# Item features in 128-partition transfers of 16 rows a packet, put in order as they leave PSUM

**Profile.** How to read it: one execution, slowest core, us unless ns; L and a number is a source line. 1 busy time by engine, 2 the same in 40 slices (tenths; PEclk the granted TensorE clock), 3 DMA queues, 4 the chain that set the end, 5 groups by cost and what they waited for, 6 DMA issues and landing times.

```text
span 1790.1 us, 23828 instructions
## 1 busy us (share of the span) xinstructions
PE 1668.9 (93%) x6278; PEld 1059.1 (59%) x6278; DVE 1525.4 (85%) x2512; ACT 598.5 (33%) x549; POOL 1233.3 (69%) x1115
## 2 busy tenths in 40 slices
PE   5899999999999999999999999999997599999960
PEld 5555555555555555555555555555565478888850
DVE  2778898998998998998998998998988678888855
ACT  2322222222222222222222222222222288888850
POOL 0476568678678678678778768768777447787870
PEclk9999999999999999999999999999998599999995
DMA  9999999999999999999999999999976732222218
GB/s 211 298 316 325 324 314 318 325 316 326 327 304 335 318 322 329 330 310 330 328 317 325 328 317 324 332 315 316 337 224 198 181 89 83 81 83 80 83 58 349
DMA packets 346818, 479.90 MB, mean 268 GB/s; under 512 B 34233, under 2 KB 337937, under 8 KB 346001
## 3 DMA queue, kind: packets, MB, share of 16 engines
q1 hardware_dynamic: 204816, 250.33, 47.6%
q10 hardware_dynamic: 130880, 206.22, 35.1%
q0 software_dynamic: 11072, 22.76, 3.8%
HBM read 443.84 MB, written 35.37 MB: 268 GB/s over the span
## 4 chain that ended last, share of the span: by engine, by line
PE 63%; DVE 15%; issue 7%; POOL 7%; DMA 4%; SPq 3%; DVEq 0%; ACT 0%; POOLq 0%; ACTq 0%
PE bank L824 31%; DVE adjT L994 8%; PE bank L928 6%; PE bank L916 6%; PE bank L837 5%; PE bank L832 5%; PE bank L834 5%; POOL y_slots L776 2%; DVE xn L982 2%; POOL adj_rest L705 2%; PE bank L419 2%; SPq L410 2%; DMA y_far<-y_slots 2%; POOL expert_regions L714 2%; PE bank L425 1%
## 5 line engine op out<-in xcount | busy, mean ns | idle before, releaser
L994 DVE STREAM_TRANSPOSE adjT<-nat 128x3328 f32<-128x3328 f32 x238 | 834.3, 3544 | 87.4 <-PE bank L837 87.4
L705 POOL TENSOR_TENSOR adj_rest<-adjT,adj_high 128x512 fp32r<-128x512 f32 (+1 forms) x600 | 733.2, 1254 | 212.1 <-ACT adj_high L599 212.1
L824 PE MATMUL bank<-adjT,h_rows 128*128 128x512 f32 (+1 forms) x1920 | 832.2, 586 | 3.5 <-DVE h_rows L965 3.0
L824 PEld LDWEIGHTS bank<-adjT,h_rows 128*128 128x128 f32 x1920 | 359.5, 190 | 417.2 <-issue 402.6
L599 ACT ACTIVATE adj_high<-adjT 128x2560 fp32r<-128x2560 f32 (+1 forms) x120 | 274.9, 2291 | 799.9 <-PE bank L837 799.7
L776 POOL DMA_INDIRECT y_slots<-spare,place_now x188 | 236.0, 1255 | 100.8 <-issue 60.7
L832 PE MATMUL bank<-adj_high,h_high 128*128 128x512 f32 (+1 forms) x600 | 278.3, 464 | 0.0
L837 PE MATMUL bank<-adj_rest,h_high 128*128 128x512 f32 (+1 forms) x600 | 235.1, 392 | 4.8 <-POOL adj_rest L705 3.4
L834 PE MATMUL bank<-adj_high,h_rest 128*128 128x512 f32 (+1 forms) x600 | 231.4, 386 | 0.0
L714 POOL DMA_INDIRECT expert_regions<-rows,dest x158 | 159.0, 1006 | 41.3 <-issue 40.7
L832 PEld LDWEIGHTS bank<-adj_high,h_high 128*128 128x128 f32 x600 | 112.9, 188 | 46.6 <-issue 27.7
(11 more groups left out here) (151 smaller groups left out, 1470.2 us busy)
## 6 DMA issues: line engine op xcount, KB each, us to landing
nat<-in_adj ACTq DMA_DIRECT2D x468, 416.0 KB, 7.8
nat<-in_adj SPq DMA_DIRECT2D x468, 416.0 KB, 7.6
spare<-expert_regions SPq DMA_DIRECT2D x47, 260.0 KB, 2.9
y_near<-y_slots SPq DMA_DIRECT2D x3, 1792.0 KB, 10.4
xin<-in_x SPq DMA_DIRECT2D x19, 256.0 KB, 9.0
x_kept<-x SPq DMA_DIRECT2D x19, 256.0 KB, 10.0
h_rows<-in_L_gnn_item_feat SPq DMA_DIRECT2D x12, 256.0 KB, 8.7
y_slots<-spare,place_now POOLq DMA_INDIRECT x188
```

Source lines behind the costliest of these rows:

```text
L705: pool.tensor_tensor(adj_rest[:, i % TS, WHOLE + j, 0:k.n], adjT[:, i % TS, WHOLE + j, 0:k.n], adj_high[:, j, 0:k.n].bitcast(F32), ALU.sub ...
L824: pe.matmul(acc[k.s][:, 0:k.n], h_rows[:, i * KP + j, :], adjT[:, i % TS, j, 0:k.n], start=(i == 0 and j == 0), stop=False)
L994: dve.transpose(adjT[:, i % TS, :, a * BLK:b * BLK].rearrange("p k (r a) -> p r k a", a=BLK), nat[:, s, 0:b - a, :].rearrange("p r (k j) - ...
```

**Timings so far.**

| | before |
|---|---|
| device time, median of 3 | 1792.8 us (1791.37 to 1794.31) |
| the profiled execution: its time, its span | 1791.84 us, 1790.1 us |
| TensorE matmul busy | 1668.9 us, 93% |
| VectorE busy | 1525.4 us, 85% |
| GpSimd busy | 1233.3 us, 69% |
| ScalarE busy | 598.5 us, 33% |
| DMA | 479.90 MB in 346818 packets, mean 268 GB/s |
| mean granted TensorE clock | 0.967 |

**Computes.**

```python
def _L0_gnn_ref(user_feat, item_feat, adj, W_item, b_item, W_user, b_user):
    h = item_feat @ W_item.T + b_item          # 10000 x 128
    b = user_feat @ W_user.T + b_user
    return jax.nn.relu(adj @ h + b)
...
x = x + _L0_gnn_ref(_layernorm(x), item_feat, adj, ...)
x = x + _L0_ffn_ref(_layernorm(x)[None], ...)  # top 2 of 8 experts, 128 -> 512 -> 128
```

**Change tried.** Before, a transfer of features filled 32 partitions with single rows of 512 bytes, in 24 transfers. After, five transfers of 128 partitions bring 16 consecutive rows (8 KB) to each partition. The columns that TensorE turns out of them are then in another order; ScalarE's copy out of PSUM, now in two strided halves a group, puts them in place. So the product for a tile waits for the copies of its whole piece of 16 tiles, and `featT` holds two pieces. The fifth piece overlaps the fourth by two tiles and lies in the space of `adj_high`. The first rows of x and the odd adjacency columns are issued ahead of the second adjacency piece, of which ScalarE's queue now takes half, during group 6. ScalarE issues a part of the first piece in each group instead of every second one. The high parts of `h` no longer wait for all of `h` on ScalarE, TensorE waits for each by itself, and GpSimd makes all six rests of `h` ahead of the first rest of the adjacency. VectorE's transposes between the groups start one group later.

```diff
--- before.py
+++ after.py
@@ -65,8 +65,9 @@
     WHOLE = KP - SPLIT
     TS = 2
     SMALL = 7
-    FEAT_PARTS = [(0, 8), (8, 24), (24, 40), (40, 56), (56, 68), (68, KT)]
-    FIRST_TURN = 9
+    FR = 16
+    FPIECES = -(-GI // (FR * BLK))
+    FIRST_TURN = 10
     assert D == P and GI * NG == KT * P and KP * PIECES == KT and 2 * PIECES % NAT == 0 and PIECES % TS == 0
 
     K = 2
@@ -176,8 +177,12 @@
         b1s = sb("b1s", [P, 2, HC])
         b2s = sb("b2s", [P, 2, 1])
         parT = sb("parT", [P, P])
-        wi_nat, wu_nat, par = (adjT[:, 1, 2, n * P:(n + 1) * P] for n in range(3))
-        featT = adjT[:, 1, 0:2, :]
+        wi_nat, wu_nat, par = (adjT[:, 1, 9, n * P:(n + 1) * P] for n in range(3))
+        featT_odd = adjT[:, 1, 9, 3 * P:3 * P + BLK]
+        featT = adjT[:, 1, 0:8, :].rearrange("p (s k) u -> p s (k u)", s=2)
+        feat_last = placed("feat_last", [P, FR, P], high_at + SPLIT * PIECES * D * 4, F32)[:]
+        assert FR * P <= SPLIT * U
+        feat_raw = [h_rows[:, n * FR:(n + 1) * FR, :] for n in range(FPIECES - 1)] + [feat_last]
 
         flat = nat[:, :, :, :].rearrange("p s r j -> p (s r j)")
         flat_T = adjT[:, :, :, :].rearrange("p s k u -> p (s k u)")
@@ -225,7 +230,7 @@
         ps_x, ps_g, ps_n2, ps_n3, ps_l, ps_w = bank[2:8]
 
         consts_loaded = sem("consts_loaded")
-        feat_loaded = [sem(f"feat_loaded{n}") for n in range(len(FEAT_PARTS))]
+        feat_loaded = [sem(f"feat_loaded{n}") for n in range(FPIECES)]
         first_loaded = sem("first_loaded")
         nat_loaded = [sem(f"nat_loaded{s}") for s in range(NAT)]
         rem_loaded = sem("rem_loaded")
@@ -241,6 +246,7 @@
         feat_turned = sem("feat_turned")
         featT_ready = sem("featT_ready")
         h_psum = sem("h_psum")
+        odd_turned = sem("odd_turned")
         h_ready = sem("h_ready")
         h_zeroed = sem("h_zeroed")
         adj_turned = sem("adj_turned")
@@ -315,9 +321,12 @@
         parT_ready = sem("parT_ready")
         b1_psum = sem("b1_psum")
 
-        item_groups = [list(range(4 * q, min(4 * q + 4, KT))) for q in range(-(-KT // 4))]
-        item_groups[-1].append(KT)
+        feat_from = [min(n * FR, KT - FR) for n in range(FPIECES)]
+        feat_groups = [(n, r) for n in range(FPIECES) for r in range(0, FR, 4)]
+        item_groups = [list(range(t, min(t + 4, KT))) for t in range(0, KT, 4)]
         NQ = len(item_groups)
+        QP = FR // 4
+        assert NQ == len(feat_groups) and KT % 4 == 2
 
         class At:
 
@@ -402,15 +411,14 @@
                               rows[s * HR * BLK:(s + 1) * HR * BLK, g * GI:g * GI + J]
                               .rearrange("(r a) j -> a r j", a=BLK)).then_inc(nat_loaded[s], 16)
 
-        def load_features(eng, ranges, parts):
-
-            for n in parts:
-                a, b = FEAT_PARTS[n]
-                for g in ranges:
-                    eng.dma_start(h_rows[g * BLK:(g + 1) * BLK, a:b, :],
-                                  item_feat[g * GI + a * BLK:g * GI + b * BLK, :].rearrange("(k j) f -> j k f", j=BLK)
-                                  ).then_inc(feat_loaded[n], 16)
-            if NG - 1 in ranges and len(FEAT_PARTS) - 1 in parts:
+        def load_features(eng, pieces):
+
+            by_group = item_feat[0:KT * P, :].rearrange("(g n) f -> g (n f)", g=NG)
+            for n in pieces:
+                a = feat_from[n] * BLK * P
+                eng.dma_start(feat_raw[n].rearrange("p r f -> p (r f)"),
+                              by_group[:, a:a + FR * BLK * P].rearrange("g (a r) -> g a r", a=BLK)).then_inc(feat_loaded[n], 16)
+            if FPIECES - 1 in pieces:
                 eng.dma_start(h_rows[0:BLK, KT, :], item_feat[REM0:N, :]).then_inc(feat_loaded[-1], 16)
 
         def turn(pe, dst, src, k):
@@ -459,7 +467,7 @@
             for dst, src in [(wi_nat, W_item), (wu_nat, W_user),
                              (bi_rows[:], b_item.rearrange("(a d) -> a d", a=1).broadcast_to([P, D]))]:
                 sp.dma_start(dst, src).then_inc(first_loaded, 16)
-            load_features(sp, range(NG), (0,))
+            load_features(sp, range(0, 3))
             sp.wait_ge(par_zero, 1)
             small = [(br_rows[:], br.rearrange("(a d) -> a d", a=1).broadcast_to([P, E])),
                      (bu_col[:], b_user.rearrange("(d a) -> d a", a=1)), (wr_sb[:], Wr),
@@ -468,7 +476,19 @@
             assert len(small) == SMALL
             for dst, src in small:
                 sp.dma_start(dst, src).then_inc(consts_loaded, 16)
-            load_features(sp, range(NG), range(1, len(FEAT_PARTS)))
+            load_features(sp, range(3, FPIECES))
+
+            def bring_x(k):
+
+                after(sp, x1_ready, k.c - 1)
+                xr = k.rows(x)
+                move_rows(sp, k, lambda t, t0, m: xin[0:m, k.s, t, :], lambda t, t0, m: xr[t0:t0 + m, :],
+                          (xin[:, k.s, :, :], xr.rearrange("(t p) d -> p t d", p=P) if not k.last else None),
+                          x_loaded[k.s], 16)
+                after(sp, rem_turned, k.c)
+                sp.dma_start(rem_nat[:, 0:k.n // BLK, :],
+                             k.rows(adj)[:, REM0:N].rearrange("(r a) j -> a r j", a=BLK)
+                             ).then_inc(rem_loaded, 16)
 
             def step(k):
                 k2 = k.back(2)
@@ -481,18 +501,12 @@
                         sp.dma_start(w2_raw[:, e, :].rearrange("p (c d) -> p c d", c=HC), W2[e, :, :].rearrange("(c p) d -> p c d", p=P)
                                      ).then_inc(w2_loaded, 16)
                 for i in range(PIECES):
+                    if starting and i == 1:
+                        bring_x(k)
                     if k.there and not (starting and i == 0):
-                        load_adj(sp, k, i, range(NG) if starting and i == 1 else (0, 1))
-                    if i == 1 and k.there:
-                        after(sp, x1_ready, k.c - 1)
-                        xr = k.rows(x)
-                        move_rows(sp, k, lambda t, t0, m: xin[0:m, k.s, t, :], lambda t, t0, m: xr[t0:t0 + m, :],
-                                  (xin[:, k.s, :, :], xr.rearrange("(t p) d -> p t d", p=P) if not k.last else None),
-                                  x_loaded[k.s], 16)
-                        after(sp, rem_turned, k.c)
-                        sp.dma_start(rem_nat[:, 0:k.n // BLK, :],
-                                     k.rows(adj)[:, REM0:N].rearrange("(r a) j -> a r j", a=BLK)
-                                     ).then_inc(rem_loaded, 16)
+                        load_adj(sp, k, i, (0, 1))
+                    if i == 1 and k.there and not starting:
+                        bring_x(k)
                     if i == 2 and k2.there:
                         sp.wait_ge(x1_ready, k2.c + 1)
                         o = k2.rows(x1_dram)
@@ -555,24 +569,36 @@
         @block.scalar
         def _(act):
             first_parts = [(s, g) for s in range(2) for g in range(NG)]
-            load_first(act, first_parts[0:3])
+
+            def high_rows(i):
+
+                act.wait_ge(h_ready, NQ + 1 if i == PIECES - 1 else -(-(i + 1) * KP // 4))
+                act.activation(h_high[:, i, :, :], h_rows[:, i * KP + WHOLE:(i + 1) * KP, :], ACT.Copy
+                               ).then_inc(h_high_ready, 1)
+
+            load_first(act, first_parts[0:4])
             act.wait_ge(wT_psum, 2)
             act.activation(wiT[:], ps_x[:, 0:D], ACT.Copy).then_inc(wT_ready, 1)
             act.activation(wuT[:], ps_x[:, D:2 * D], ACT.Copy).then_inc(wT_ready, 1)
-            for q in range(NQ):
-                if q % 2 == 1 and q < 10:
-                    load_first(act, first_parts[3 + q // 2:4 + q // 2])
+            for q, (n, r) in enumerate(feat_groups):
+                load_first(act, first_parts[q + 4:q + 5])
+                if q == 6:
+                    load_adj(act, At(0, 0, 0), 1, (2, 3))
 
                 act.wait_ge(feat_turned, q + 1)
-                after(act, h_psum, q - 1)
-                w = P * len(item_groups[q]) - (P - BLK) * (q == NQ - 1)
-                act.activation(featT[:, q % 2, 0:w], bank[4 + q % 2][:, 0:w], ACT.Copy).then_inc(featT_ready, 1)
+                after(act, h_psum, (n - 1) * QP)
+                to = featT[:, n % 2, :].rearrange("p (k g b r) -> p r g k b", g=NG, b=2, r=FR)[:, r:r + 4, :, :, :]
+                of = bank[4 + q % 2][:, :].rearrange("p (r g k b) -> p r g k b", r=4, g=NG, b=2)
+                for b in range(2):
+                    ins = act.activation(to[:, :, :, :, b], of[:, :, :, :, b], ACT.Copy)
+                if q == NQ - 1:
+                    act.wait_ge(odd_turned, 1)
+                    ins = act.activation(featT_odd, ps_g[:, 0:BLK], ACT.Copy)
+                ins.then_inc(featT_ready, 1)
             act.wait_ge(par_turned, 1)
-            act.activation(parT[:], ps_g[:, 0:P], ACT.Copy).then_inc(parT_ready, 1)
-            act.wait_ge(h_ready, NQ + 1)
```

(82 more changed lines are left out.)

**Estimate beforehand.** The prediction took TensorE to bound the kernel from its first adjacency matmul. Starting that 10 us earlier and saving 3.5 us behind it summed to 13.5 us, for 1779.3 us, range 1773 to 1787.

**Outcome.** Run time went up by 2.7%.

The changed kernel took 1842.05 us (median of 4 runs, 1838.72 to 1848.36) against 1793.55 us before; the ratio is 1.0274 with a 95% interval of 1.0239 to 1.0309. It is slower by 48.5 us, where 13.5 us faster was forecast. In the profiled executions the span went from 1790.1 to 1837.5 us, by 47.4 us.

A forecast was written before the change was run, and what follows sets the result against it.

The forecast's parts named there:

- start near 10 us: Item stage: with few, large packets, feature pieces land ahead of use and TensorE starts near 10 us.
- The way to slower that the prediction named: ScalarE's copies and issues, or starved adjacency parts, put the first adjacency matmul near 61 us: 1797 us; slower overall 0.06.
- The start that was forecast, 46.5 us: First adjacency matmul: 29 + 12.3 + 3.2 gives 45, with 1.5 us for waits 46.5, 10 us earlier.
- the rows of group 10 at VectorE at 29 us: Item stage: four cold turns end about 14 us, then 11 x 1.35 us brings group 10's rows at 29.
- ScalarE's two strided copies: Item stage: two copies of 256 columns should take about 0.8 us a group, under TensorE's 1.33.
- VectorE's tail: Item stage's end: nine groups at 1.37 us (12.3 us), then about 3.2 us for the last group and four transposes.
- the 1.5 us put in for waits on adjacency parts: Before the first adjacency matmul: 1.5 us added for waits on adjacency parts, taking 45 us to 46.5.
- 3.5 us forecast: Behind the first adjacency matmul: most of 2.0 + 1.3 us of waits goes, and eight low-clock tiles may gain a little.

**Why the prediction was wrong.**

**The main cause.** The prediction said that few, large packets would land the features ahead of their use, and let TensorE start near 10 us. That step failed, and it alone turned the sign. The change merged 24 feature transfers into five of 128 partitions whose source counts the four ranges of items in its outermost dimension, and such a transfer ran on four of the 16 DMA engines. In the changed kernel the DMA share was 0.25 and 0.28 of 16 engines at 75 and 81 GB/s from 15 to 27 us, while all compute engines stood, with exactly four packets under way in 94% of the time from 15 to 20 us. TensorE waited 57.1 us for features in five waits, against 10.7 us before, and the first adjacency matmul started at 108.73 us in place of 56.28. From there on the kernel is bound by TensorE, so nearly all of the 52.45 us reached the end: less 4.80 us won behind it, the span grew by 47.4 us. The way to slower that the prediction named, a start near 61 us because of ScalarE's copies and issues or of late adjacency parts, was another one: up to this start TensorE waited 0.3 us for ScalarE's copies.

Two runs show that it is the number of engines. With each piece in four transfers of 32 partitions, at the same packets of 8 KB and the same bytes, the share was 1.03, the waits for features were 6.5 us, and the kernel took 1791.11 us against 1796.22 us of the kernel before. With each piece in two transfers of 64 partitions, each with two ranges as outermost dimension, the share was 0.13 (two engines), the rate 43 GB/s, and the time 1886.58 us in one run. So neither the size of the packets nor the number of partitions set the rate.

The Trainium skill, "DMA: Bandwidth & Descriptors", section "Why a DMA increments its semaphore by 16 and not by 1", states the rule: a transfer uses the largest number of engines, up to 16, that divides the sizes of the slowest dimension above size one in both of its access patterns. With 4 and 128 that is four, with 2 and 64 two, and with 32 and 32 sixteen. The shares of 0.25, 0.13 and 1.03 agree with it. It also says that, for transfers issued from SyncE or ScalarE as here, these are the lowest-numbered engines; the two transfers of 64 partitions together filling only 0.13 of the engines agrees with that.

**The start that was forecast, 46.5 us.** Even with each piece in four transfers, on all 16 engines, the first adjacency matmul came at 57.39 us, so terms of the sum were too low beside the main cause. (Its terms, 29, 12.3, 3.2 and 1.5 us, add up to 46.0; 46.5 came of rounding up.) The stage works in 20 groups of four tiles, counted from 0; the sum had the rows of group 10 at VectorE at 29 us, and they came at 42.29. Of these 13.3 us, 5.35 are the start: the first piece landed by 15.35 us and not by 10, for which the prediction had no row. All of its 1 MB is needed before the first turn, while adjacency parts and later pieces share the engines; how much each of these costs was not tried. Larger packets gave little there: between 5 and 50 us the DMA engines moved 218 GB/s before and 235 GB/s with four transfers, and they were full in both. The first four groups of turns took 5.3 us (15.35 to 20.64) and not 4: 1.3 more, which is the 1.35 us (0.27 and 1.08) that TensorE waited there for ScalarE's copies. The ten groups from 20.64 to 40.76 took 20.1 us and not 13.5: 6.6 more. In these, ScalarE's DMA issues for the second adjacency piece, which the prediction named only for the slow side, held its copies for 4.14 us, so that one group took 4.24 us in place of 1.33; and groups at slow turns took 2.61, 1.91, 2.65 and 1.96 us. The last two of those stand behind the pause, at a granted clock of 0.60 and 0.67. ScalarE's two strided copies took 1.07 us a group and not 0.8. That is under 1.33 and so cost nothing in the groups of that length, but not in the first four, where turns follow each other without products. VectorE's tail from 42.29 us was as forecast, 15.1 us against 15.5, and the 1.5 us put in for waits on adjacency parts did not arise.

**ScalarE's issues.** With those of the second adjacency piece moved behind its last copy, the first adjacency matmul came at 55.34 us, 2.05 us earlier, and not by the whole 4.14: the waits for ScalarE fell from 4.1 to 0.3 us, and those for features rose from 6.5 to 10.5 us. That kernel took 1786.21 us, ratio 0.9964 (0.9951 to 0.9977) to the kernel before. It is not told apart by its time from the kernel with four transfers, 0.9977 (0.9962 to 0.9991). Its start is only 0.9 us ahead of the 56.28 us before: the landing of the transfers holds the item stage next.

**Behind the first adjacency matmul, 3.5 us forecast** for early x, early rests and a better clock. Here the mechanism was right and the size somewhat low: 4.80 us. The first eight tiles took 9.38 us (108.73 to 118.11) in place of 9.95 (56.28 to 66.23), 0.57 less. The products behind them, up to the second piece, took 4.28 us in place of 8.51, 4.23 less. The waits counted in this stretch before were 1.6 us for GpSimd and 1.3 us for the normalised x, 2.9 us together, and they understate what the rests cost: GpSimd began its rests of the adjacency at 66.09 us before, just ahead of the first product that needs one, and TensorE went at its pace of 1.25 us a tile (67.76 to 69.01). After, GpSimd began at 113.36 us, 4.75 us ahead of the first fp32r product, and a tile took 0.69 us (119.21 to 119.90). With the early x, the earlier high parts and the early rests alone, and the feature transfers as they were, the kernel took 1789.41 us against 1792.44 us (ratio 0.9983, 0.9973 to 0.9993), and the second adjacency piece began 14.74 us behind the first in place of 18.46. How this splits between the early x and the early rests was not tried.

**What held.** TensorE bounds the adjacency stage, in the changed kernel too: up to 1340 us it waited 3.7 us for the last rows of h and 0.4 us for x, behind the item stage. A shift of the start so went into the time nearly whole. With four transfers a piece the start was 1.1 us later than before, the second adjacency piece 4.80 us earlier (69.94 against 74.74), and the kernel 5.1 us faster.

**What to carry to other kernels.**

Before merging transfers, write down the outermost dimension of both sides as the instruction carries it: the 128-partition tile here, with a source made of four ranges, was a transfer of four, and the number of partitions did not help. In a trace, look at the busy share of the DMA engines next to the rate: the shares of 4/16 and 2/16 that stayed while TensorE waited for a transfer were a matter of how many engines had the work, and not a limit of bandwidth, as four transfers moved 243 GB/s in the same stretch. And when a stage's DMA engines are already full, price a larger packet by the rate it adds there, and keep DMA issues off the queue of an engine whose copies are on the chain.

**What the hardware did that was not expected.**

- Features in packets of 8 KB, with some adjacency rows beside them, moved 75 to 81 GB/s in total on four engines from 15 to 27 us and 105 GB/s from 74 to 80 us, and on two engines 43 GB/s: 19 to 26 GB/s an engine. With two transfers a piece on one queue, 14 engines stayed idle (a share of 0.13).
- A queue stopped at its issues while 12 engines were idle (from 15 us on, at a share of 0.25): on the changed kernel's SyncE queue the issue of a 4 KB constant behind the first three pieces of features took 17.07 us, up to 21.3 us, and the last two pieces were issued only at 42.40 and 43.21 us. That this late issue cost time is not shown, as TensorE got the third piece only at 65.05 us. Before, with all 16 engines full, the issue of the last 20 feature transfers took 29.89 us.

```profile
4.22 17.07 SPq L478 DMA_DIRECT2D br_rows<-in_L_ffn_br  x1
...
42.40 0.76 SPq L419 DMA_DIRECT2D h_rows<-in_L_gnn_item_feat  x1
43.21 18.23 SPq L419 DMA_DIRECT2D feat_last<-in_L_gnn_item_feat  x1
```

- With all 16 engines full, packets of 16 times the size brought the total from 218 to 235 GB/s only, beside adjacency parts of the same size (5 to 50 us).
